# Head sums: a turn of two heads moved to the middle of the slot, and the scaling moved from GpSimd to VectorE by way of PSUM

## The chip, the cores and the metric

The kernel runs on one core of one Trainium2 chip. The metric is the device time of one launch in microseconds (us). Engines are named as in the profile: PE is TensorE, PEld its weight loads, DVE is VectorE, ACT is ScalarE, POOL is GpSimd and SP is SyncE, which here only issues DMAs.

## The reference

One transformer layer whose norms are modulated by a condition, on 8 batches (B) of 1024 tokens (P) of width 256 (D), all in fp32:

```
mod = silu(c) @ wmod                       # per batch: shift, scale, gate, twice
h   = layernorm(x) * (1 + ca) + sa
x   = x + ga * attention(h)                # 16 heads of 64; softmax(q k^T / 8) v, then w_o
h   = layernorm(x) * (1 + cb) + sb
x   = x + gb * experts(h)                  # router over 8 experts, each takes its 512 best tokens
```

The change lies in the attention alone: for each head, the weighted sum of the values is divided by the sum of the weights, the heads are set side by side, and the result is multiplied by `w_o`.

## The kernel before

The attention runs over 128 heads in all (8 batches of 16), one head a "slot" `g`; `t` is the number of the head in its batch. The order of every engine's work in a slot is written out by hand, in one loop over `g` for each engine (PE from L1231, DVE from L981, ACT from L702, POOL from L587, SP from L448); the engines wait for each other by semaphores. In slot `g` these things run woven together:

- PE computes the scores of head `g` in eight tiles of 128 keys by 1024 queries (`scores`, two pairs of matmuls into `st_ps`); the row maxima of head `g+1` (`max_tile` 0 to 7 into `max_ps`, which DVE's `reduce_max` reads); and queries and keys of head `g+2` in two halves (`project`, fill P of the bank `ms_ps`).
- ACT takes the exponential of each score tile (`exp_tile`, `prob`) and rounds it to half precision (`phi_tile`, `p_hi`); POOL computes the rest (`low`, `p_lo`). So each weight is a pair of halves, as are the values.
- PE sums head `g-1`'s values with these weights, in four pairs of query tiles (`weighted(g-1, p)`, L1176) into one bank, `pv_ps`: 128 columns of parts and the sum of the weights, for each of two query tiles.
- DVE's `collect` (L828) adds the two parts of a pair into `pv_sum` (L835) and takes the reciprocal of the sum of the weights (`pv_inv`, L836). After that PE may fill `pv_ps` with the next pair. POOL's `scale_pair` (L539) multiplies the two into `heads` (L544), later, as its own queue comes to it.

`heads` holds two heads side by side. When both are there, PE transposes them (`turn_heads`, L1098, fill T of `ms_ps`, in two halves of four query tiles) and ACT copies them to `heads_t` (`heads_turned`, L660). The first half, T(pg, 0), is turned in the even slot after the pair's second head, the second half at the start of the odd slot behind it.

The bank `ms_ps` serves all small products, one after the other: P (two per slot, read by ACT's `high` and then DVE's `lows`), V (the values of the next group of four heads, `values`, read by ACT's `value_high` and DVE's `value_low`, L814), T, O (the output projection of one query tile, `project_out`, added to `x1_sb` by DVE's `add_out`), and in a few slots H (turns of the second norm's output, `turn_h2`, t = 9 and 13), L (turns of the first norm's, `turn_norm`, t = 13, read by DVE's `modulate`) and G (router logits, t = 11 and 15). A slot with t = 0 has two V fills. `number_fills` (L129) numbers all fills in the order in which PE makes them; a fill waits until the one before is read out (`free_for`), and `filled`/`freed` turn a fill's number into a semaphore value for those who wait. O is there in all slots from t = 10 of the first batch on.

At the end of a slot PE computes the row of maxima (`max_row`), for which it waits for DVE's `negate`, and ACT and DVE copy it (`crow`) for the next slot's scores.

Of the kernel before, what the change touches and what calls it, by code (L numbers as in the profile page):

```python
# [5 lines left out]
F32 = mybir.dt.float32  # L6
# [5 lines left out]
ALU = mybir.AluOpType  # L12
# [5 lines left out]
PART = 128  # L18
# [43 lines left out]
def attention_phase(nc, k):  # L62
# [63 lines left out]
    def number(*key):  # L126
        fill_no[key] = len(fill_no)

    def number_fills():  # L129
        for i in range(2 * KT):  # L130
            number("L", 0, i)
        number("P", 0, 0)
        number("P", 0, 1)
        for f in range(4):
            number("V", 0, f)
        number("P", 1, 0)
        number("P", 1, 1)
        for g in range(G):
            if turned_early(g) is not None:
                number("T", turned_early(g), 1)  # L140
            if g + 2 < G:
                number("P", g + 2, 0)
            if routed(g):
                number("H", *routed(g), 0)
                number("H", *routed(g), 1)
            if g + 2 < G:
                number("P", g + 2, 1)
            if next_norm(g):
                number("L", next_norm(g), 0)
            if values_second(g):  # L150
                number("V", *values_second(g))
            if next_norm(g):
                number("L", next_norm(g), 1)
            if values_first(g):
                number("V", *values_first(g))
            if next_norm(g):
                number("L", next_norm(g), 2)
                number("L", next_norm(g), 3)
            if turned_late(g) is not None:
                number("T", turned_late(g), 0)  # L160
            if logits_of(g):
                number("G", *logits_of(g))
            if projected_out(g):
                number("O", *projected_out(g))
# [3 lines left out]
    with ExitStack() as ctx:  # L168
# [39 lines left out]
        neg_max = sb("neg_max", [PART, NQ], BF16)  # L208
        pv_sum = sb("pv_sum", [PART, 2, 2, N], F32)
        pv_inv = sb("pv_inv", [PART, 2, 2], F32)  # L210
# [275 lines left out]
        def _(pool):  # L486
# [51 lines left out]

            def scale_pair(g, p):  # L539
                odd = g % 2  # L540
                pool.wait_ge(pv_ev, 8 * g + 2 * p + 2)
                if not odd and g >= 2:
                    pool.wait_ge(ms_full, filled("T", g // 2 - 1, p // 2))
                nc.gpsimd.tensor_tensor(heads[:, 2 * p:2 * p + 2, odd * N:(odd + 1) * N], pv_sum[:, p % 2],  # L544
                                        pv_inv[:, p % 2, :].unsqueeze(2).to_broadcast([PART, 2, N]),
                                        ALU.mult).then_inc(head_ok, 1)

            def scale_wo(b, a):
# [38 lines left out]
            for g in range(G):  # L587
                b, t = divmod(g, H)
                for j in range(NQ):
# [4 lines left out]
                    if j == 5 and t in (6, 10) and b > 0:  # L594
                        inv_std2(b - 1, (t - 6) // 4)
                    if g > 0 and j in (1, 2):
                        scale_pair(g - 1, j - 1)
                    if g > 0 and j in (4, 5):
                        scale_pair(g - 1, j - 2)
                    if next_norm(g) and j in (4, 5):  # L600
# [16 lines left out]
                if t == 14:  # L617
                    scale_wo(b, 1)
            for p in range(4):
                scale_pair(G - 1, p)  # L620
            for a in range(2):
# [3 lines left out]
        def _(act):  # L625
# [76 lines left out]
            for g in range(G):  # L702
# [23 lines left out]
                if values_second(g):  # L726
                    value_high(*values_second(g))
                exp_tile(n + 5)
                phi_tile(n + 5)
                if next_norm(g):  # L730
# [7 lines left out]
                if next_norm(g):  # L738
                    norm_high(next_norm(g), 3)
                if turned_late(g) is not None:  # L740
                    heads_turned(turned_late(g), 0)
                exp_tile(n + 7)
# [14 lines left out]
        def _(dve):  # L757
# [70 lines left out]
            def collect(g, p, bank=pv_ps):  # L828
                m = 4 * g + p
                dve.wait_ge(pv_mm, m + 1)  # L830
                if m >= 2:
                    dve.wait_ge(head_ok, m - 1)
                src = bank[:, 0:2 * VW].rearrange("p (q w) -> p q w", q=2)
                parts = src[:, :, 0:2 * VLO].rearrange("p q (v n) -> p q n v", v=2)
                nc.vector.tensor_reduce(pv_sum[:, p % 2], parts[:, :, 0:N, :], AX.X, ALU.add).then_inc(pv_ev, 1)  # L835
                nc.vector.reciprocal(pv_inv[:, p % 2, :], src[:, :, N]).then_inc(pv_ev, 1)  # L836

            def add_out(b, a, q):
# [216 lines left out]
        def _(pe):  # L1055
# [120 lines left out]
            def weighted(g, p):  # L1176
# [7 lines left out]
                if 4 * g + p and not (last and p):  # L1184
                    pe.wait_ge(pv_ev, 2 * (4 * g + p))
                bank = tail_pv(p) if last else pv_ps
# [44 lines left out]
            for g in range(G):  # L1231
# [38 lines left out]
                if more:  # L1270
                    max_tile(g + 1, 5)
                if g > 0:
                    weighted(g - 1, 3)
# [11 lines left out]
                if next_norm(g):  # L1285
                    turn_norm(next_norm(g), 3)
                if turned_late(g) is not None:
                    turn_heads(turned_late(g), 0)
                if logits_of(g):
# [18 lines left out]
            for q in range(NQ):  # L1308
# [6 lines left out]
                mm.then_inc(tail_mm, 1)  # L1315
            pe.wait_ge(pv_ev, 8 * G)
            for a in range(2):
# [570 lines left out]
```

## Time and profile before

| | |
|---|---|
| median of 3 runs | 3626.39 us (3625.66 to 3628.04) |
| the profiled execution's own time | 3625.76 us |
| its span, first to last instruction | 3623.9 us |
| mean granted TensorE clock | 0.969 of full speed |
| busy, share of the span | PE 91%, POOL 79%, ACT 74%, DVE 63%, PEld 59% |
| DMA queues of SP | 20.6% of 16 engines' time |

Busy shares are of the whole span; the attention loop lies between 135 and 3213 us. "Idle before" is the time in which an engine stood ahead of an instruction, with what ended it. A line of the code names a helper, so that L1102 stands for every turn of heads and L1110 for every output projection. Ends of PE's matmuls are modelled, so that rows of instructions in a row overlap.

### The profile page before, as it was taken

What the parts mean: (1) busy time and instruction counts of PE and PEld (TensorE: products, weight loads), DVE (VectorE), ACT (ScalarE), POOL (GpSimd) and SP (SyncE); (2) the same over time, 40 slices, a digit from 0 to 9 for tenths busy, and PEclk for the clock granted to TensorE, in tenths of its full rate; (3) what the DMA queues carried; (4) which work ended last, traced back from release to release, by engine and by line L of the source; (5) the groups of instructions that cost most, each with busy time, mean ns of one, the idle gap of its engine ahead of it and who ended that gap; (6) DMA issues with size and microseconds to landing.
All of it is one profiled execution on the core that took longest, in us unless ns stands there. A gap on an engine that the chain in (4) does not pass through costs nothing. (4 is left out here: it accounts for less than half of the span.)

```text
span 3623.9 us, 77240 instructions
## 1 busy us (share of the span) xinstructions
PE 3302.8 (91%) x30155; PEld 2148.9 (59%) x30155; DVE 2300.2 (63%) x4535; ACT 2687.2 (74%) x2939; POOL 2850.1 (79%) x2134
## 2 busy tenths in 40 slices
PE   4899999999999999999999999999999999971787
PEld 1455666666666666666666666666666666661665
DVE  4666666666666666666666666666666666647564
ACT  2788888877888888877887788878887888840544
POOL 1698888987898879987898789887998779840554
PEclk7999999999999999999999999999999999985998
DMA  4212121222122121212122212212121212112353
GB/s 102 63 40 51 48 64 44 60 52 52 44 54 57 47 62 48 59 49 64 43 60 53 52 44 53 58 46 62 48 59 49 52 43 63 50 45 37 97 124 66
DMA packets 244243, 205.48 MB, mean 57 GB/s; under 512 B 65952, under 2 KB 238504, under 8 KB 243888
## 3 DMA queue, kind: packets, MB, share of 16 engines
q1 hardware_dynamic: 236208, 187.94, 20.6%
q0 software_dynamic: 7680, 12.72, 1.7%
q8 instruction: 233, 3.82, 0.4%
q14 instruction: 122, 1.00, 0.1%
HBM read 75.96 MB, written 23.39 MB: 27 GB/s over the span
## 5 line engine op out<-in xcount | busy, mean ns | idle before, releaser
L536 POOL TENSOR_TENSOR p_lo<-prob,p_hi 128x1024 f16<-128x1024 f32 x1020 | 2169.6, 2132 | 461.5 <-ACT p_hi L685 453.5
L822 DVE TENSOR_REDUCE row_max<-max_ps 128x1 f32<-128x512 f32 x2048 | 1314.8, 684 | 390.1 <-PE max_ps L1146 335.7
L679 ACT ACTIVATE prob<-st_ps,exp_scale 128x1024 f32<-128x1024 f32 x1024 | 1135.8, 1109 | 265.6 <-PE st_ps L1168 258.3
L685 ACT ACTIVATE p_hi<-prob 128x1024 f16<-128x1024 f32 x1024 | 1083.0, 1058 | 142.0 <-PE pv_ps L1202 86.3
L1193 PE MATMUL pv_ps<-v_all,p_hi 128*128 128x129 f16 x8144 | 628.2, 220 | 5.2 <-DVE pv_inv L836 4.5
L1146 PE MATMUL max_ps<-k_hl,q_hh 128*128 128x512 f16 x2048 | 614.0, 380 | 18.1 <-DVE row_max L822 7.9
L1168 PE MATMUL st_ps<-q_lc,k_h 128*128 128x512 f16 x2048 | 612.2, 381 | 9.1 <-ACT q_lc L644 8.4
L1161 PE MATMUL st_ps<-q_hh,k_hl 128*128 128x512 f16 x2048 | 610.6, 380 | 0.0
L1193 PEld LDWEIGHTS pv_ps<-v_all,p_hi 128*128 128x128 f16 x8144 | 507.4, 98 | 125.5 <-DVE pv_inv L836 32.7
L1202 PE MATMUL pv_ps<-v_all,p_lo 128*128 128x65 f16 x8144 | 415.3, 193 | 6.6 <-POOL p_lo L536 6.0
L1168 PEld LDWEIGHTS st_ps<-q_lc,k_h 128*128 128x128 f16 x2048 | 199.7, 98 | 255.6 <-ACT q_lc L644 20.5
L1202 PEld LDWEIGHTS pv_ps<-v_all,p_lo 128*128 128x128 f16 x8144 | 342.9, 97 | 8.4 <-POOL p_lo L536 7.9
L1146 PEld LDWEIGHTS max_ps<-k_hl,q_hh 128*128 128x128 f16 x2048 | 192.5, 98 | 236.7 <-DVE row_max L822 20.8
L1110 PE MATMUL ms_ps<-wo_sb,heads_t 128*128 128x256 f32 x944 | 263.9, 403 | 39.3 <-ACT heads_t L664 33.4
L799 DVE SCALAR_TENSOR_TENSOR qk_lo<-ms_ps,qk_hi 128x512 f16<-128x512 f32 x256 | 174.4, 681 | 186.1 <-ACT qk_hi L640 186.1
L835 DVE TENSOR_REDUCE pv_sum<-pv_ps 128x128 f32<-128x256 f32 x509 | 214.8, 422 | 121.0 <-PE pv_ps L1202 120.7
L1123 PE MATMUL ms_ps<-h_hi,w 128*128 128x512 f16 x1024 | 266.2, 383 | 18.1 <-ACT h_t L668 11.6
L806 DVE TENSOR_SCALAR q_lc<-max_ps 1x512 f16<-1x512 f32 x128 | 87.3, 682 | 226.7 <-PE max_ps L1153 226.5
L1110 PEld LDWEIGHTS ms_ps<-wo_sb,heads_t 128*128 128x128 f32 x944 | 167.2, 192 | 105.5 <-issue 72.0
L1161 PEld LDWEIGHTS st_ps<-q_hh,k_hl 128*128 128x128 f16 x2048 | 174.2, 98 | 80.1 <-issue 1.1
L544 POOL TENSOR_TENSOR heads<-pv_sum,pv_inv 128x128 f32<-128x128 f32 x512 | 206.5, 403 | 8.6 <-DVE pv_inv L836 8.6
L1123 PEld LDWEIGHTS ms_ps<-h_hi,w 128*128 128x128 f16 x1024 | 94.1, 98 | 158.2 <-ACT heads_t L664 28.7
(258 smaller groups left out, 3357.4 us busy)
## 6 DMA issues: line engine op xcount, KB each, us to landing
q_hh<-qk_hi SPq DMA_DIRECT2D x512, 64.0 KB, 2.0
k_hl<-qk_hi SPq DMA_DIRECT2D x256, 64.0 KB, 1.9
k_h<-qk_hi SPq DMA_DIRECT2D x256, 64.0 KB, 2.0
k_hl<-qk_lo SPq DMA_DIRECT2D x256, 64.0 KB, 2.1
q_lc<-qk_lo SPq DMA_DIRECT2D x256, 64.0 KB, 2.0
w_sb<-in_L_ffn_w_dram SPq DMA_DIRECT2D x16, 1024.0 KB, 6.4
w<-w_dram SPq DMA_DIRECT2D x126, 128.0 KB, 2.3
xin<-in_L_attn_inputs_dram SPq DMA_DIRECT2D x8, 1024.0 KB, 5.6
```

Of the source, the lines that this page charges most:

```text
L536: nc.gpsimd.tensor_tensor(p_lo[:, n % RP, :], prob[:, n % RB, :], p_hi[:, n % RP, :], ALU.subtract).then_inc(plo_ok, 1)
L679: nc.scalar.activation(prob[:, n % RB, :], st_ps[n % 2][:], ACT.Exp, scale=exp_scale[:, 0:1]).then_inc(exp_ok, 1)
L685: nc.scalar.activation(p_hi[:, n % RP, :], prob[:, n % RB, :], ACT.Copy).then_inc(phi_ok, 1)
L822: nc.vector.tensor_reduce(row_max[:, i, h:h + 1], max_ps[:, half_cols(h)], AX.X, ALU.max).then_inc(max_red, 1)
L835: nc.vector.tensor_reduce(pv_sum[:, p % 2], parts[:, :, 0:N, :], AX.X, ALU.add).then_inc(pv_ev, 1)
L1110: mm = nc.tensor.matmul(ms_ps[:, 0:D], heads_t[:, a * (NP // 2) + i, tile_cols(q)], wo_sb[:, a, i, :], start=(i == 0), stop=(i == NP // 2 ...
L1123: mm = nc.tensor.matmul(ms_ps[:], w16[g % 2][:, part, kt, :], rows[:, kt, half_cols(h)], start=(i == 0 and kt == 0), stop=(i == 2 and kt = ...
L1146: mm = nc.tensor.matmul(max_ps[:, half_cols(h)], q_hh[u][:, tile_cols(i)], k_hl[u][:, half_cols(h)], start=True, stop=True)
L1161: nc.tensor.matmul(st_ps[j % 2][:, half_cols(h)], k_hl[g % QB][:, tile_cols(j)], q_hh[g % QB][:, half_cols(h)], start=True, stop=False)
L1168: mm = nc.tensor.matmul(st_ps[j % 2][:, half_cols(h)], k_h1[g % QB][:, tile_cols(j)], q_lc[g % QB][:, half_cols(h)], start=False, stop=True)
L1193: nc.tensor.matmul(o, p_hi[:, (n + kb) % RP, tile_cols(q)], v_all[gi % 2][:, kb, g % HG, 0:VHI], start=(kb == 0), stop=False)
L1202: mm = nc.tensor.matmul(o[:, 0:VLO], p_lo[:, (n + kb) % RP, tile_cols(q)], v_all[gi % 2][:, kb, g % HG, 0:VLO], start=False, stop=(kb == N ...
```

## The change

Two things are changed. The first half-turn T(pg, 0) of an even slot moves, on PE, from behind the eighth tile of maxima to behind the sixth, ahead of `weighted(g-1, 3)`; on ACT its copy moves from behind `phi_tile(n+6)` to ahead of `phi_tile(n+5)`; and the numbering puts it ahead of V. And `collect` does all of the scaling on DVE: the reciprocal first, then the sum of the two parts into free columns of the same PSUM bank, then the multiply from there into `heads`. POOL's `scale_pair` and the buffer `pv_sum` are gone, and PE waits for the multiply (`head_ok`) before it fills `pv_ps` again.

```
@@ number_fills
+            if turned_late(g) is not None:
+                number("T", turned_late(g), 0)
             if values_first(g):
                 number("V", *values_first(g))
...
-            if turned_late(g) is not None:
-                number("T", turned_late(g), 0)
@@ gpsimd
-            def scale_pair(g, p):
-                odd = g % 2
-                pool.wait_ge(pv_ev, 8 * g + 2 * p + 2)
-                if not odd and g >= 2:
-                    pool.wait_ge(ms_full, filled("T", g // 2 - 1, p // 2))
-                nc.gpsimd.tensor_tensor(heads[:, 2 * p:2 * p + 2, odd * N:(odd + 1) * N], pv_sum[:, p % 2],
-                                        pv_inv[:, p % 2, :].unsqueeze(2).to_broadcast([PART, 2, N]),
-                                        ALU.mult).then_inc(head_ok, 1)
...
-                    if g > 0 and j in (1, 2):
-                        scale_pair(g - 1, j - 1)
-                    if g > 0 and j in (4, 5):
-                        scale_pair(g - 1, j - 2)
@@ scalar
                 exp_tile(n + 5)
+                if turned_late(g) is not None:
+                    heads_turned(turned_late(g), 0)
                 phi_tile(n + 5)
...
-                if turned_late(g) is not None:
-                    heads_turned(turned_late(g), 0)
                 exp_tile(n + 7)
@@ vector
             def collect(g, p, bank=pv_ps):
-                m = 4 * g + p
+                m, odd = 4 * g + p, g % 2
                 dve.wait_ge(pv_mm, m + 1)
-                if m >= 2:
-                    dve.wait_ge(head_ok, m - 1)
                 src = bank[:, 0:2 * VW].rearrange("p (q w) -> p q w", q=2)
+                total = bank[:, 2 * VW:2 * VW + 2 * N].rearrange("p (q n) -> p q n", q=2)
                 parts = src[:, :, 0:2 * VLO].rearrange("p q (v n) -> p q n v", v=2)
-                nc.vector.tensor_reduce(pv_sum[:, p % 2], parts[:, :, 0:N, :], AX.X, ALU.add).then_inc(pv_ev, 1)
                 nc.vector.reciprocal(pv_inv[:, p % 2, :], src[:, :, N]).then_inc(pv_ev, 1)
+                nc.vector.tensor_reduce(total, parts[:, :, 0:N, :], AX.X, ALU.add).then_inc(pv_ev, 1)
+                if not odd and g >= 2:
+                    dve.wait_ge(ms_full, filled("T", g // 2 - 1, p // 2))
+                dve.wait_ge(pv_ev, 2 * m + 2)
+                nc.vector.tensor_tensor(heads[:, 2 * p:2 * p + 2, odd * N:(odd + 1) * N], total,
+                                        pv_inv[:, p % 2, :].unsqueeze(2).to_broadcast([PART, 2, N]),
+                                        ALU.mult).then_inc(head_ok, 1)
@@ tensor
-                    pe.wait_ge(pv_ev, 2 * (4 * g + p))
+                    pe.wait_ge(head_ok, 4 * g + p)
...
                 scores(g, 5)
                 if more:
                     max_tile(g + 1, 5)
+                if turned_late(g) is not None:
+                    turn_heads(turned_late(g), 0)
                 if g > 0:
                     weighted(g - 1, 3)
...
-                if turned_late(g) is not None:
-                    turn_heads(turned_late(g), 0)
                 if logits_of(g):
```

## Rows read from the trace of the kernel before

**Rows 1.** Stretches: from:to, length, busy us per engine, clock, DMA share, GB/s.

```profile
135.00:3213.00 3078.00, 2963.21 (x28135) 1900.64 (x28133) 1992.44 (x3921) 2502.78 (x2706) 2655.50 (x1974) 1.00 0.21 52
1382.04:1405.00 22.96, 22.94 (x221) 14.84 (x220) 15.76 (x31) 19.06 (x21) 22.38 (x17) 1.00 0.18 42
1429.14:1452.96 23.82, 23.24 (x222) 14.77 (x221) 15.75 (x31) 19.18 (x21) 23.66 (x20) 1.00 0.17 40
1452.96:1478.08 25.12, 23.33 (x222) 14.79 (x221) 15.76 (x31) 20.02 (x23) 25.12 (x21) 1.00 0.22 58
1503.08:1527.22 24.14, 23.14 (x221) 14.73 (x220) 15.76 (x31) 20.02 (x23) 21.17 (x22) 1.00 0.32 83
```

**Rows 2.** Groups of instructions: count, busy us, mean ns, idle before, releasers.

```profile
L1110 PE MATMUL ms_ps<-wo_sb,heads_t 128*128 128x256 f32 x944 | 263.9, 403 | 39.3 <-ACT heads_t L664 33.4 <-DVEq L795 5.8
...
L544 POOL TENSOR_TENSOR heads<-pv_sum,pv_inv 128x128 f32<-128x128 f32 x512 | 206.5, 403 | 8.6 <-DVE pv_inv L836 8.6
...
L1102 PE MATMUL ms_ps<-ident,heads 128*128 128x128 f32 x504 | 77.7, 277 | 29.3 <-DVE v_all L814 27.5 <-POOL heads L544 1.8
...
L842 DVE TENSOR_TENSOR x_sb<-ms_ps,x_sb 128x256 f32<-128x256 f32 x62 | 26.3, 425 | 26.7 <-PE ms_ps L1110 26.7
```

**Rows 3.** Timeline of PE, even slot (t = 10): start, length, instruction, idle before.

```profile
1521.59 0.59 PE L1146 MATMUL max_ps<-k_hl,q_hh 128*128 128x512 f16 x2
1522.63 0.63 PE L1102 MATMUL ms_ps<-ident,heads 128*128 128x128 f32 x4 [0.45 <-DVE v_all L814]
...
1523.53 0.59 PE L1168 MATMUL st_ps<-q_lc,k_h 128*128 128x512 f16 x2
1524.68 1.10 PE L1110 MATMUL ms_ps<-wo_sb,heads_t 128*128 128x256 f32 x4 [0.56 <-ACT heads_t L664]
```

**Rows 4.** Timeline of ACT and DVE, the same slot.

```profile
1519.19 1.06 ACT L685 ACTIVATE p_hi<-prob 128x1024 f16<-128x1024 f32 x1 [0.70 <-PE pv_ps L1202]
...
1521.73 0.75 DVE L814 SCALAR_TENSOR_TENSOR v_all<-ms_ps,v_back,v_all 128x512 f16<-128x512 f32 x1 [0.86 <-ACT v_all L651]
...
1522.40 1.28 DVE L822 TENSOR_REDUCE row_max<-max_ps 128x1 f32<-128x512 f32 x2
...
1523.71 0.17 DVE L826 TENSOR_REDUCE neg_max<-row_max 128x8 bf16<-128x16 f32 x1
```

**Rows 5.** Timeline of DVE and PE, odd slot (t = 11), between pairs 2 and 3.

```profile
1540.50 1.29 DVE L822 TENSOR_REDUCE row_max<-max_ps 128x1 f32<-128x512 f32 x2
1541.70 0.41 DVE L835 TENSOR_REDUCE pv_sum<-pv_ps 128x128 f32<-128x256 f32 x1
1542.03 0.16 DVE L836 RECIPROCAL pv_inv<-pv_ps 128x2 f32<-128x2 f32 x1
...
1542.24 0.51 PEld L1193 LDWEIGHTS pv_ps<-v_all,p_hi 128*128 128x128 f16 x8 [0.26 <-DVE pv_inv L836]
...
1542.31 0.62 PE L1193 MATMUL pv_ps<-v_all,p_hi 128*128 128x129 f16 x8
```

**Rows 6.** Timeline of DVE and PEld, the same slot, between pairs 0 and 1.

```profile
1533.27 0.42 DVE L835 TENSOR_REDUCE pv_sum<-pv_ps 128x128 f32<-128x256 f32 x1 [0.31 <-PE pv_ps L1202]
...
1534.15 0.65 PEld L1193 LDWEIGHTS pv_ps<-v_all,p_hi 128*128 128x128 f16 x8
```

**Rows 7.** Timeline of DVE and PE, slot with t = 13: `lows`, turns of h2 and norm.

```profile
1583.01 0.67 DVE L799 SCALAR_TENSOR_TENSOR qk_lo<-ms_ps,qk_hi 128x512 f16<-128x512 f32 x1
...
1583.82 0.63 PE L1087 MATMUL ms_ps<-ident,x_sb 128*128 128x128 f32 x4
...
1597.15 0.66 PE L1080 MATMUL ms_ps<-ident,xin 128*128 128x128 f32 x4 [0.53 <-DVEq L795]
```

**Rows 8.** Timeline of PE, start of the weighted sums, t = 8.

```profile
1458.46 0.20 PE L1202 MATMUL pv_ps<-v_all,p_lo 128*128 128x65 f16 x1 [0.79 <-POOL p_lo L536]
```

**Rows 9.** Timeline of DVE and PE, slot with t = 0.

```profile
1670.58 0.75 DVE L814 SCALAR_TENSOR_TENSOR v_all<-ms_ps,v_back,v_all 128x512 f16<-128x512 f32 x1 [1.14 <-ACT v_all L651]
...
1670.88 0.62 PE L1193 MATMUL pv_ps<-v_all,p_hi 128*128 128x129 f16 x8
```

More of the change, by code:

```diff
@@ L208, in attention_phase @@
         neg_max = sb("neg_max", [PART, NQ], BF16)
-        pv_sum = sb("pv_sum", [PART, 2, 2, N], F32)
         pv_inv = sb("pv_inv", [PART, 2, 2], F32)
@@ L618, in _ @@
                     scale_wo(b, 1)
-            for p in range(4):
-                scale_pair(G - 1, p)
             for a in range(2):
@@ L1315, in _ @@
                 mm.then_inc(tail_mm, 1)
-            pe.wait_ge(pv_ev, 8 * G)
+            pe.wait_ge(head_ok, 4 * G)
             for a in range(2):
```

## The prediction

> **What bounds the kernel now.** I read the slice view first: TensorE (PE) is the one engine that is nearly always full. The view by stretches says how full in the attention loop: from 135 to 3213 us PE is busy for 2963 of 3078 us at the full clock, POOL for 2656, ACT for 2503, DVE for 1992 [rows 1]. So time is gained only where PE stands still, and work added to DVE costs only where PE waits for it. The chain of waits is no help here: it covers the tail of the program.
>
> Next I compared single slots (one slot is one head: eight score tiles and what is woven between them). An odd slot without extras takes 22.96 us, an even one 24.14, though each holds one turn of heads [rows 1]. The groups say what the even ones lose: 62 turns wait for DVE's `v_all`, 59 output projections for ACT's `heads_t` [rows 2]. The timeline gives the order [rows 3]: after the eighth maxima PE stands ahead of the turn, and again ahead of the projection, because all these products share one bank, `ms_ps`, and each must be read out before the next.
>
> How long is a stop? Back to back, one pair of 512-column matmuls starts 0.43 us after another though its row says 0.59 (ends are modelled), so a printed idle time is 0.16 short of the loss. The turn could have started at 1521.59 + 0.43 = 1522.02 and started at 1522.63: 0.61 lost. The projection could have started at 1523.53 + 0.43 = 1523.96 and started at 1524.68: 0.72 lost. The turn itself fills 1523.53 - 0.43 - 1522.63 = 0.47 [rows 3].
>
> **The turn in the middle.** In an even slot the fills of `ms_ps` now go P, P, T, V, O in place of P, P, V, T, O. The turn's own 0.47 is only moved.
> - T no longer waits for V. In its new place the fill before it is P(g+2,1), which `lows` has read out before `reduce_max(4)`, 1.8 us earlier (1540.50 against 1542.31 in the neighbouring slot) [rows 5], so it finds the bank free. Of the 62 slots, 7 have t = 0, where a second V stands ahead of the new place: DVE ends it at 1670.58 + 0.75 = 1671.33 while PE is there at 1670.88 [rows 9]. With the signal a stop of 0.5 stays. Gain: 55 x 0.61 + 7 x 0.1 = 34.3 us.
> - O no longer waits for T's copy. Next in line is V's low half on DVE; V starts 0.47 later, so that ends at 1521.73 + 0.75 + 0.47 = 1522.95 [rows 4]. PE gets to O at 1522.02 + 0.47 + 0.86 (scores 7) = 1523.35, 0.4 later. All 0.72 goes: 59 x 0.72 = 42.5 us.
> - ACT's copy of T (0.6) now stands ahead of `phi_tile(n+5)`, which had 0.70 idle ahead of it while it waited for weighted sum 3 [rows 4], and that ends 0.47 later still. The copy is hidden. V waits for it too: exp 5 ends at 1519.19 - 0.70 = 1518.49, the copy at 1519.1; PE came to V 2.17 (V's 1.31, scores 6) before 1521.59 and now 0.47 later, at 1519.89. Cost 0 with 0.8 of cover; without the cover V and everything behind it would shift.
>
> **The multiply on DVE.** `collect` was a reduce (0.42) and a reciprocal (0.16), and PE refilled `pv_ps` after it. Now it is reciprocal, reduce into PSUM, a wait for both, the multiply, and PE waits for that.
> - Multiply: no DVE row has this shape. Two 512-element reduces take 1.29 with an overlap of 0.08, 0.68 each; the one of 256 takes 0.42: 1.02 ns an element [rows 5]. The add out of PSUM with 256 elements takes 425 ns [rows 2], so one with 128 takes 425 - 131 = 294. Bounds: 0.16 (the two-element reciprocal) and 0.42. I take 0.29, between two rows of one slope.
> - Reduce into PSUM: DVE writes no PSUM before. Bounds: 0.27 (256 elements without the fixed part) and 0.55 (128 more elements, if reading and writing took turns). I take 0.42, the same instruction's row.
> - The wait on itself: `negate` starts at 1523.71, 0.03 after the last reduce ends (1522.40 + 1.28) [rows 4], while pairs without a wait overlap by 0.08 (1541.70 + 0.41 against 1542.03) [rows 5]. From its start the collect is 0.16 - 0.08 + 0.42 + 0.03 + 0.29 = 0.82 us against 0.34 + 0.16 = 0.50, or 0.49 where DVE is late: 0.33 more.
>
> The Trainium skill ("VectorE: DVE Perf Modes", section "The DRAIN you can't avoid") has the next Vector instruction start only once the pipeline is empty, so that a semaphore wait "costs nothing extra here". By it the lengthening would be 0.22 and the cost below some 8 us less; this case's overlap of 0.08 speaks against it.
>
> Where does PE feel the 0.33?
> - Pair 2 to pair 3. DVE is late there, coming from `lows` and `reduce_max(4)`: in an odd slot the collect runs from 1541.70 to 1542.19 and PE's weight load follows at 1542.24, with the matmul at 1542.31, when it was due [rows 5]. The margin is nil and all 0.33 is lost. In even slots T now fills 0.47 in between: cost 0, 0.14 to spare. Of 64 odd slots I take those with t = 9 (7) and t = 13 (8) as covered, where PE has other turns ahead of pair 3 or was held up before: 49 x 0.33 = 16.2 us; uncovered they would add 5.
> - Pair 0 to pair 1, in every slot. The collect starts at 1533.27 and PE's load comes at 1534.15 [rows 6]. The multiply ends at 1534.09, with 0.05 of signal 1534.14. Cost 0, margin nil: each 0.1 above my durations costs 127 x 0.1 = 13 us.
> - `lows(g+2,0)` is queued behind collect 0 and goes 0.33 later. In slots with h2 PE's turn waits for it already (1583.01 + 0.67 = 1583.68, turn at 1583.82) [rows 7]: 14 x 0.33 = 4.6 us. Elsewhere PE needs it 3 us later, and the copies on SP's queue behind it serve the head after next.
> - The norm's third turn, in 7 slots, waits for `modulate`, queued behind collect 3 [rows 7]: 2.3 us.
> - Behind collects 1 and 3 stand `reduce_max(3)`, `reduce_max(6)`, then `value_low`, which has 0.86 idle ahead of it [rows 4]: 0. Where DVE takes the layer's statistics: 1 us.
>
> Cost: 24 us.
>
> **GpSimd loses 512 x 0.40 us** [rows 2]. It isn't the bound, but it falls behind where it normalises rows: the slots with t = 7 and 8 take 23.82 and 25.12 us against 22.96 and 24.14, and PE waits for `p_lo` there (six rows of 0.8 like the one shown) [rows 1, 8]. The excess is 0.86 + 0.98 = 1.84, x 6 = 11 us. The relief of 1.6 us a slot is more than the lateness, but the slots get shorter too: I take 10, bounds 0 and 11.
>
> **Sum.** -34.3 - 42.5 + 24 - 10 = -63 us. The profiled execution took 3625.76 (span 3623.9, and 1.9 around it): 3563. The median shown is 0.6 above that execution, so 3563 stands for it too within a microsecond: 1.7% less. The expert stage after 3245 us isn't touched.
>
> **The rivals.**
> 1. A dearer DVE chain. For it: the write into PSUM, unseen so far, and two margins of nil. At both upper bounds the chain is 0.26 longer: 70 exposed waits x 0.26 = 18, pair 1 127 x 0.26 = 33, even pair 3 55 x (0.26 - 0.14) = 7: 3563 + 58 = 3621, and 3592 at half of it. Against: reads from PSUM and the reduce's slope agree.
> 2. The stop moves to the row of maxima. In the shortened even slots DVE's V low ends at 1522.95, the last reduces at 1524.15 and `negate` at 1524.35; PE is there at 1523.35 + 1.04 = 1524.39. If DVE runs 0.3 later at that place, all slots lose it: 127 x 0.3 = 38, giving 3601. Against: DVE waits for ACT there, and 0.86 of idle time swallows 0.33.
> 3. Slower. The collects hold up DVE's queue so long that PE waits in every slot, first at pair 1, then for `row_max`. With some 197 exposed waits (127 + 70) the net gain of 63 is gone when each is 0.32 longer than I say, that is a collect lengthened by 0.65, beyond both upper bounds; at 0.75 the time is 3626 + 197 x 0.1 = 3646. For it: no slack at two of four pairs. Against: DVE is busy for 15.8 of 24 us [rows 1].
> 4. The change doesn't do what it says: T stops in its new place as it did in the old (sums not ready, or the bank not free), and only O gains: 3563 + 34 = 3597. Against: the pair it turns was collected a third of a slot before.
>
> **How the numbers follow.** The forecast as worked out (3548 to 3577) 0.62; rival 1 0.18; rival 2 0.08; rival 4 0.05; rival 3 0.05; still faster than 3548 0.02. The range of 3548 to 3604 takes in rivals 2 and 4 and most of 1. A measurement of this kernel can tell a change of about 0.2% (7 us) from none. Faster 0.93, within it 0.02 (rival 1 at its end), slower 0.05.
>
> **What would show it.** Right: even slots of about 22.8 us and odd ones of 23.3; the turn's group with `v_all` as releaser in 7 cases only, the projection's without `heads_t`; `pv_ps` waiting for DVE's `heads` in odd slots only; multiply rows of 0.29 and reduce rows of 0.42; no wait for `p_lo` at t = 8. Wrong: PE idle ahead of the second pair in every slot (rival 1), ahead of `max_row` (2), of `max_ps` for `row_max` (3), or a turn still behind a stop in most even slots (4).

## The result, and the profile after

The changed kernel takes 3576.93 us (median of 4 runs, 3576.00 to 3578.55) against 3626.9 (4 runs, 3625.66 to 3628.04): a ratio of 0.9863, 95% interval 0.9846 to 0.9880, 50 us or 1.4% less. The forecast was 3563, so the direction and most of the gain came, and 14 us did not: 3576.93 lies at the upper end of the 3548 to 3577 that stood for the forecast as worked out. The profiled execution took 3576.0 us with a span of 3574.3; a summed cost below is set against 3625.76 - 3576.0 = 49.8 us.

The stretches of the changed kernel, with the columns of [rows 1] (from:to, length, busy us of PE, PEld, DVE, ACT, POOL, clock, DMA share, GB/s), lead to the place of every difference. They are, in order: the attention loop (it ends some 50 us earlier than before); an odd slot (t = 5); t = 7; t = 8; an even slot (t = 10); and t = 11.

```profile
135.00:3165.00 3030.00, 2950.91 (x28150) 1910.46 (x28149) 2121.70 (x4428) 2497.47 (x2706) 2476.53 (x1467) 1.00 0.21 53
1360.41:1383.84 23.43, 23.16 (x221) 14.76 (x222) 16.75 (x35) 19.45 (x22) 23.27 (x15) 1.00 0.17 41
1406.63:1430.51 23.88, 23.30 (x220) 14.79 (x220) 16.75 (x35) 19.45 (x22) 23.47 (x24) 1.00 0.17 40
1430.51:1453.32 22.81, 22.79 (x220) 14.93 (x221) 16.75 (x35) 19.55 (x22) 22.62 (x15) 1.00 0.21 53
1478.87:1501.67 22.80, 22.78 (x221) 14.92 (x222) 16.75 (x35) 19.55 (x22) 18.29 (x15) 1.00 0.34 88
1501.67:1528.36 26.69, 26.07 (x236) 16.98 (x236) 16.52 (x35) 20.67 (x23) 25.40 (x18) 0.96 0.15 36
```

The even slot fell from 24.14 [rows 1] to 22.80 us, 1.34 less; the plain odd slot rose from 22.96 [rows 1] to 23.43, 0.47 more; t = 8 fell from 25.12 [rows 1] to 22.81. DVE's busy time in a slot rose by 1.0 us, POOL's over the loop fell by 180. Slot by slot from one row of maxima to the next, 126 slots add up to 49.45 us less, all but 0.4 us of the difference.

The groups of the changed kernel (busy us, mean ns, then idle time before them with its releasers) that answer to [rows 2]:

```profile
L1182 PE MATMUL pv_ps<-v_all,p_hi 128*128 128x129 f16 x8144 | 628.6, 220 | 15.9 <-DVE heads L823 15.2 <-ACT p_hi L669 0.6
L1099 PE MATMUL ms_ps<-wo_sb,heads_t 128*128 128x256 f32 x944 | 261.0, 400 | 5.1 <-DVEq L779 5.1
L819 DVE TENSOR_REDUCE pv_ps<-pv_ps 128x128 f32<-128x256 f32 x509 | 209.8, 412 | 0.0
L1112 PEld LDWEIGHTS ms_ps<-h_hi,w 128*128 128x128 f16 x1024 | 94.1, 98 | 166.2 <-ACT heads_t L648 37.0 <-ACT h_t L652 18.4 <-DVE qk_lo L783 4.4
L823 DVE TENSOR_TENSOR heads<-pv_ps,pv_inv 128x128 f32<-128x128 f32 x509 | 148.4, 292 | 36.2 <-DVE pv_ps L819 1.4
L1091 PE MATMUL ms_ps<-ident,heads 128*128 128x128 f32 x504 | 75.8, 273 | 3.1 <-DVE v_all L798 3.1
```

The projection's wait for `heads_t` (33.4 us) is gone, the turn's wait for `v_all` fell from 27.5 to 3.1 us, which is the seven slots with t = 0, and a new wait stands ahead of the weighted sums: 15.2 us for DVE's multiply. Of these, 4.5 us are one wait in the last slot, where the kernel before waits 4.1 us for `pv_inv`; the other 10.7 us are 48 waits of 0.22, each short of the loss as the prediction says of printed idle times.

The even slot, PE and DVE of the changed kernel (start, length, instruction, idle before):

```profile
1499.32 0.59 PE L1135 MATMUL max_ps<-k_hl,q_hh 128*128 128x512 f16 x2
...
1500.18 0.59 PE L1157 MATMUL st_ps<-q_lc,k_h 128*128 128x512 f16 x2
1500.62 1.03 PE L1099 MATMUL ms_ps<-wo_sb,heads_t 128*128 128x256 f32 x4
1501.67 0.61 PE L1142 MATMUL max_ps<-ident_bf,neg_max 128*1 128x128 bf16 x8
...
1499.46 0.76 DVE L798 SCALAR_TENSOR_TENSOR v_all<-ms_ps,v_back,v_all 128x512 f16<-128x512 f32 x1 [0.52 <-ACT v_all L635]
1501.44 0.17 DVE L810 TENSOR_REDUCE neg_max<-row_max 128x8 bf16<-128x16 f32 x1
```

Where [rows 3] had two stops, PE now goes on at its own pace: from the eighth maxima at 1499.32 to the projection at 1500.62 lie 1.30 us, three pairs of matmuls at 0.43. DVE has read V out by 1499.46 + 0.76 = 1500.22, the 0.4 ahead of the projection that were forecast. The next limit is in sight: `negate` ends at 1501.61 and the row of maxima starts at 1501.67, so a later DVE would show there.

The odd slot (t = 11), between pairs 2 and 3, answers to [rows 5]:

```profile
1517.79 0.16 DVE L818 RECIPROCAL pv_inv<-pv_ps 128x2 f32<-128x2 f32 x1
1517.86 0.41 DVE L819 TENSOR_REDUCE pv_ps<-pv_ps 128x128 f32<-128x256 f32 x1
1518.38 0.29 DVE L823 TENSOR_TENSOR heads<-pv_ps,pv_inv 128x128 f32<-128x128 f32 x1
...
1518.72 0.45 PEld L1182 LDWEIGHTS pv_ps<-v_all,p_hi 128*128 128x128 f16 x8 [0.66 <-DVE heads L823]
...
1517.96 0.59 PE L1135 MATMUL max_ps<-k_hl,q_hh 128*128 128x512 f16 x2
1518.73 0.63 PE L1182 MATMUL pv_ps<-v_all,p_hi 128*128 128x129 f16 x8 [0.17 <-DVE heads L823]
```

PE was due at 1517.96 + 0.43 = 1518.39 and came at 1518.73: 0.34 lost, 0.06 after the multiply's end at 1518.67. That leaves 0.47 - 0.34 = 0.13 to 0.14 of the longer odd slot, which no step of the prediction has. It lies at the start of the slot, ahead of the projection P(g+2, 0). The changed kernel, PE and then ACT:

```profile
1504.47 0.60 PE L1091 MATMUL ms_ps<-ident,heads 128*128 128x128 f32 x4
...
1505.34 0.59 PE L1157 MATMUL st_ps<-q_lc,k_h 128*128 128x512 f16 x2
1506.03 1.04 PE L1112 MATMUL ms_ps<-h_hi,w 128*128 128x512 f16 x4
...
1504.38 1.10 ACT L663 ACTIVATE prob<-st_ps,exp_scale 128x1024 f32<-128x1024 f32 x1
1505.38 0.59 ACT L648 ACTIVATE heads_t<-ms_ps 128x512 f32<-128x512 f32 x1
```

And the same place in the kernel before:

```profile
1528.28 1.11 ACT L679 ACTIVATE prob<-st_ps,exp_scale 128x1024 f32<-128x1024 f32 x1 [0.26 <-PE st_ps L1168]
1529.30 0.59 ACT L664 ACTIVATE heads_t<-ms_ps 128x512 f32<-128x512 f32 x1
...
1528.52 0.60 PE L1102 MATMUL ms_ps<-ident,heads 128*128 128x128 f32 x4
...
1529.38 0.59 PE L1168 MATMUL st_ps<-q_lc,k_h 128*128 128x512 f16 x2
1529.94 1.04 PE L1123 MATMUL ms_ps<-h_hi,w 128*128 128x512 f16 x4
```

Before, ACT had 0.26 idle ahead of the exponential and copied the turn 0.78 after the turn's start; P came 0.13 later than due (1529.38 + 0.43). Now the even slot ends 1.34 earlier, ACT runs without a gap, its copy comes 0.91 after the turn's start, and P comes 0.26 late. The group above agrees: weight loads of P that wait for `heads_t` had 28.7 us of idle time and have 37.0.

### The profile page after: what moved, and what is told of

Same layout as the page of the kernel before. It is cut to its first block and busy times, and to the rows that moved or that the text cites. A ratio compares the mean times of both kernels' runs of the same rounds, so it can differ in the third digit from the quotient of the medians.

```text
span 3574.3 us, 76729 instructions
## 1 busy us (share of the span) xinstructions
PE 3289.6 (92%) x30154; PEld 2158.8 (60%) x30155; DVE 2430.6 (68%) x5047; ACT 2682.0 (75%) x2939; POOL 2669.6 (75%) x1622
## 5 line engine op out<-in xcount | busy, mean ns | idle before, releaser
L1182 PE MATMUL pv_ps<-v_all,p_hi 128*128 128x129 f16 x8144 | 628.6, 220 | 15.9 <-DVE heads L823 15.2
L819 DVE TENSOR_REDUCE pv_ps<-pv_ps 128x128 f32<-128x256 f32 x509 | 209.8, 412 | 0.0
L823 DVE TENSOR_TENSOR heads<-pv_ps,pv_inv 128x128 f32<-128x128 f32 x509 | 148.4, 292 | 36.2 <-DVE pv_ps L819 1.4
L818 DVE RECIPROCAL pv_inv<-pv_ps 128x2 f32<-128x2 f32 x509 | 84.3, 166 | 127.5 <-PE pv_ps L1191 127.1
```

The source lines that it names most:

```text
L819: nc.vector.tensor_reduce(total, parts[:, :, 0:N, :], AX.X, ALU.add).then_inc(pv_ev, 1)
L1182: nc.tensor.matmul(o, p_hi[:, (n + kb) % RP, tile_cols(q)], v_all[gi % 2][:, kb, g % HG, 0:VHI], start=(kb == 0), stop=False)
```

## The experiments

All were timed in five rounds beside the kernel before (`multiply_twice` has four runs), which took 3628.85 us in the first four experiments and 3630.14 in the last four, where it had taken 3626.9 beside the changed kernel. So differences between medians of different experiments are good to some 3 us, and the ratios are the better comparison. "Odd" and "even" below are the lengths of plain slots against the kernel before; the changed kernel has +0.48 and -1.34.

**The turn alone** (`turn_only`): T and its copy in the new place, the scaling as it was (SBUF sum, GpSimd multiply, PE waits for sum and reciprocal). The edit is shown against the changed kernel, as are all below.

```
-                nc.vector.tensor_reduce(total, parts[:, :, 0:N, :], AX.X, ALU.add).then_inc(pv_ev, 1)
...
+                nc.vector.tensor_reduce(pv_sum[:, p % 2], parts[:, :, 0:N, :], AX.X, ALU.add).then_inc(pv_ev, 1)
@@ gpsimd: scale_pair and its four calls are back
@@ tensor
-                    pe.wait_ge(head_ok, 4 * g + p)
+                    pe.wait_ge(pv_ev, 2 * (4 * g + p))
```

> The turn in the middle alone; the scaling stays on GpSimd as before. Theory A (the odd slots' lengthening of 0.48 us is 0.34 from the longer collect ahead of pair 3 and 0.14 from ACT, which comes late to the odd slot because the even one is 1.34 us shorter): even slots 22.8 us, odd slots +0.14 us against before, with the projection of queries and keys still waiting for ACT's heads_t 0.1 longer; the GpSimd wait of 6 x 0.9 at t = 8 comes back, and some more because the slots are shorter. Sum: 55 x -1.34, 62 x +0.14, no change at t = 8's wait, 0 to 10 us of new GpSimd waits: 3560 to 3570, near 3563, so faster than the changed kernel by 7 to 17 us. Rival R (the 0.14 too is DVE's: its longer collects push its queue, ACT has nothing to do with it): odd slots as before, 3551 to 3561. Rival P (GpSimd's relief is what made the turn possible: the turn now waits for its scaled heads): turns wait for heads of POOL in most even slots, 3577 or more.

Measured: 3570.30 us, ratio 0.9836 (0.9822 to 0.9849): a shade over its range. Even slots -1.34, odd +0.14: the late copy is there without any work added to DVE, so it comes from the turn part of the change. At t = 7 the slot is 1.72 to 2.97 us longer, since the turn there waits for POOL's `heads`, six times and some 2.1 us each. The group of this kernel:

```profile
L1102 PE MATMUL ms_ps<-ident,heads 128*128 128x128 f32 x504 | 76.4, 274 | 15.6 <-POOL heads L544 12.4 <-DVE v_all L814 3.1
```

Together with the slots before and behind it, t = 7 then gains between nothing and 0.3 us a batch, where the changed kernel gains 3.6. Against the whole change the turn alone is no slower and probably faster: 0.9836 (0.9822 to 0.9849) against 0.9863 (0.9846 to 0.9880), and 3574.4 against 3576.0 us in the profiled executions, though its own was the slowest of its five. What the multiply's move gives back at t = 7 and 8 it takes again ahead of pair 3 and in the slots with t = 9 and 13.

**The scaling alone** (`scale_only`): sums in PSUM and DVE's multiply, T in its old place.

```
@@ number_fills, scalar, tensor (the same move in each)
-            if turned_late(g) is not None:
-                number("T", turned_late(g), 0)
             if values_first(g):
                 number("V", *values_first(g))
...
+            if turned_late(g) is not None:
+                number("T", turned_late(g), 0)
```

> The collect on VectorE alone (sum in PSUM, multiply, PE waits for it); the turn stays where it was. Theory A: the collect ahead of pair 3 is now uncovered in even slots too: odd slots +0.34 us and not +0.48 (ACT isn't late, since the even slots are long again), even slots +0.34 us; GpSimd's relief gives 8 us. 49 x 0.34 + 55 x 0.34 + 14 x 0.3 + 7 x 0.3 - 8 = +34: 3655 to 3665, slower than before. Rival R (the 0.14 is DVE's): odd slots +0.48 us, 3662 to 3672. Rival Q (the even slots' stops behind V and T swallow the late pair 3): even slots unchanged, 3636 to 3646.

Measured: 3655.85 us, ratio 1.0073 (1.0060 to 1.0087), inside the range. Odd slots +0.34, with no 0.14 on top; even slots +0.27, since T doesn't cover pair 3 there. Slots t = 7 and 8 are 0.54 and 0.71 shorter: the relief of POOL is 0.88 and 0.98. In the profiled executions the two parts give -51.3 (turn) and +29.8 (scaling), -21.5 in sum, and together they give -49.8: T ahead of pair 3 hides the multiply in even slots (some 62 x 0.27 = 17 us), and POOL's relief takes off the loss at t = 7 (some 11 us: over t = 6 to 8 of six batches the parts give -1.0 and -5.5 us and together they give -21.3; of these 14.8 us, 12 x 0.27 are counted with the even slots).

**The sum in SBUF** (`sum_in_sbuf`): DVE multiplies from SBUF, and PE waits for sum and reciprocal only.

```
-                total = bank[:, 2 * VW:2 * VW + 2 * N].rearrange("p (q n) -> p q n", q=2)
+                total = pv_sum[:, p % 2]
@@ tensor
-                    pe.wait_ge(head_ok, 4 * g + p)
+                    pe.wait_ge(pv_ev, 2 * (4 * g + p))
```

> The changed kernel, but the sum goes to SBUF and PE waits only for the reduce and the reciprocal, not for the multiply. Theory A (PE's 0.34 ahead of pair 3 in odd slots is the wait for the multiply): pv_ps is free 0.4 us earlier, the odd slots lose 0.3 us again and the time is 3577 - 49 x 0.3 = 3562; multiply rows stay at 0.29. Rival S (two SBUF inputs make the multiply share an access with GpSimd, whose p_lo runs 2.13 us at a time): multiply rows of 0.3 to 2 us, DVE late for the row maxima, p_lo rows longer than 2.13; 3590 or more.

Measured: 3813.29 us, ratio 1.0506 (1.0492 to 1.0520), far slower: the multiply is held up. Two groups, and one multiply beside POOL's `p_lo`, of this kernel:

```profile
L824 DVE TENSOR_TENSOR heads<-pv_sum,pv_inv 128x128 f32<-128x128 f32 x512 | 641.2, 1252 | 36.3 <-DVE pv_sum L820 1.4
L1136 PE MATMUL max_ps<-k_hl,q_hh 128*128 128x512 f16 x2048 | 661.6, 383 | 173.3 <-DVE row_max L807 158.8 <-DMA q_lc<-qk_lo 5.9 <-issue 4.0
...
1413.97 1.76 DVE L824 TENSOR_TENSOR heads<-pv_sum,pv_inv 128x128 f32<-128x128 f32 x1
...
1413.45 2.13 POOL L536 TENSOR_TENSOR p_lo<-prob,p_hi 128x1024 f16<-128x1024 f32 x1 [0.30 <-ACT p_hi L670]
...
1474.63 0.29 DVE L824 TENSOR_TENSOR heads<-pv_sum,pv_inv 128x128 f32<-128x128 f32 x1
```

A multiply that starts while `p_lo` runs ends at 1415.73, 0.15 after `p_lo` (1415.58); one that meets none takes 0.29. Of the 512, 436 start while a `p_lo` runs, and each of them ends 0.14 to 0.25 us after it; of the other 76 the longest takes 374 ns. The mean is 1252 ns instead of 292, and the time comes back to PE as a wait for the row maxima that are queued behind. The Trainium skill says this of SBUF ("SBUF — State Buffer", section "SBUF: two separate sides"): a DVE instruction with two SBUF inputs and a GpSimd instruction that reads SBUF exclude each other for the whole instruction. These rows agree for DVE's side; GpSimd's `p_lo` kept its mean of 2132 ns. So the sum in PSUM isn't a detail: it is what keeps the multiply at 292 ns, and the price is that PE's bank stays taken for the multiply too. The theory under test, that the 0.34 is the wait for the multiply, can't be read from this run, since the late row maxima cover it; the third pair on GpSimd, below, tries it.

**The copy on DVE** (`copy_on_dve`): the copy of the early turn, which ACT does late in odd slots, goes to DVE.

```
@@ scalar, odd slot
-                if turned_early(g) is not None:
-                    heads_turned(turned_early(g), 1)
@@ vector, ahead of the slot's first reduce_max
+                if turned_early(g) is not None:
+                    heads_turned_early(turned_early(g))
...
+                nc.vector.tensor_copy(heads_t[:, pg % NP, half_cols(1)], ms_ps[:]).then_inc(ms_free, 2)
```

> The changed kernel, but the second half-turn's copy, at the start of an odd slot, is DVE's and no longer ACT's. Theory A (ACT comes 0.13 late to this copy, and the projection behind it waits for it): DVE is idle there, copies from 0.6 us after the turn's start, so the projection starts 0.2 us earlier than in the changed kernel and the odd slots come back from +0.48 to about +0.28: 62 x -0.2 = -12, 3565. Rival R (the 0.14 is DVE's queue, which gets 0.68 us longer): odd slots +0.5 or more, 3577 to 3590.

Measured: 3567.09 us, ratio 0.9827 (0.9814 to 0.9841). The total is near the expected one, the mechanism gave half: odd slots +0.37, 0.11 less than in the changed kernel and not 0.2. DVE of this kernel, then PE:

```profile
1501.26 0.69 DVE L827 COPY heads_t<-ms_ps 128x512 f32<-128x512 f32 x1 [1.32 <-PE ms_ps L1095]
...
1500.55 0.60 PE L1095 MATMUL ms_ps<-ident,heads 128*128 128x128 f32 x4
...
1501.42 0.59 PE L1161 MATMUL st_ps<-q_lc,k_h 128*128 128x512 f16 x2
1502.01 1.04 PE L1116 MATMUL ms_ps<-h_hi,w 128*128 128x512 f16 x4
```

DVE was waiting and started 0.71 after the turn's start, 0.20 sooner than ACT, but its copy takes 0.69 against 0.59, so P is still 0.16 late. The gain is 8.9 us between the profiled executions, 59 x 0.11 = 6.5 of it by this count; the rest fits with fewer stretches of lower clock, below.

**V first** (`v_first`): in odd slots, V stands ahead of pair 3, to cover the late collect.

```
@@ tensor, odd slots
+                    values(*values_first(g))        # ahead of weighted(g - 1, 3)
...
-                    values(*values_first(g))        # behind max_tile(g + 1, 6)
@@ scalar: value_high goes ahead of phi_tile(n + 5) likewise
```

> In the odd slots alone the value product V and the evacuation of its high half move ahead of the scores of pair 3 that follow the collect of pair 2, so that the 1.31 us of V lie between the release of pair 2's PSUM bank and its next use. Theory (the 0.34 us that the PE idles behind the multiply in 49 odd slots is the price of the late collect, and is a wait and nothing else): the idle group 'weighted <- DVE heads' (15.2 us after) goes, 49 x 0.34 = 16.6 us less, to about 3560 us (3556 to 3566). Rival (it is only the order of the exponentials on ScalarE that sets the slot: what the PE gains there it gives back, as each exponential after V is handed over later): no change or slower, 3575 to 3600; the release shows in the waits for the exponentials, and the odd slots stay 0.48 us longer than before or grow.

Measured: 3601.43 us, ratio 0.9922 (0.9908 to 0.9936). The wait went, and the time didn't. The groups of this kernel:

```profile
L1184 PE MATMUL pv_ps<-v_all,p_hi 128*128 128x129 f16 x8144 | 628.1, 220 | 6.5 <-DVE heads L825 5.8 <-ACT p_hi L669 0.6
L1137 PE MATMUL max_ps<-k_hl,q_hh 128*128 128x512 f16 x2048 | 623.2, 381 | 46.0 <-DVE row_max L808 35.9 <-DMA q_lc<-qk_lo 5.9 <-issue 4.0
```

and its odd slot t = 11, PE and then DVE:

```profile
1532.46 0.59 PE L1159 MATMUL st_ps<-q_lc,k_h 128*128 128x512 f16 x2
1533.35 0.39 PE L1137 MATMUL max_ps<-k_hl,q_hh 128*128 128x512 f16 x1 [0.29 <-DVE row_max L808]
1533.95 0.39 PE L1137 MATMUL max_ps<-k_hl,q_hh 128*128 128x512 f16 x1 [0.21 <-DVE row_max L808]
...
1532.61 1.28 DVE L808 TENSOR_REDUCE row_max<-max_ps 128x1 f32<-128x512 f32 x2
```

PE finished pair 3 some 0.97 later than in the changed kernel, so collect 3 and the row maxima queued behind it on DVE are 0.97 later, and PE finds `max_ps` not read out, twice: 1533.35 - 1532.89 = 0.46 and 1533.95 - 1533.57 = 0.38. The odd slots are 0.90 longer than before. The theory (cover the late collect) fell; the rival had the sign, but named the wrong engine: PE waits for no exponential in the loop of this kernel, and 120 times for `row_max`.

**The third pair back on GpSimd** (`third_on_gpsimd`): pair 2 alone is summed into SBUF and multiplied by GpSimd as before.

```
@@ vector, collect
+                if p == 2:
+                    if g >= 2:
+                        dve.wait_ge(head_pool, g - 1)
+                    nc.vector.tensor_reduce(pv_sum[:, odd], parts[:, :, 0:N, :], AX.X, ALU.add).then_inc(pv_ev, 1)
+                    nc.vector.reciprocal(pv_inv[:, 2 + odd, :], src[:, :, N]).then_inc(pv_ev, 1)
+                    return
@@ gpsimd, behind the fifth p_lo
+                    if g > 0 and j == 4:
+                        scale_third(g - 1)
@@ tensor, ahead of pair 3
+                    if p == 3:
+                        pe.wait_ge(pv_ev, 2 * (4 * g + p))
```

> The changed kernel with pair 2 alone collected as in the kernel before: its sum into SBUF, its multiply on GpSimd; pairs 0, 1 and 3 stay summed in PSUM and scaled by VectorE. Pair 3's matmuls then wait for the sum and the reciprocal only, some 0.33 us less. Theory (late multiply of pair 2 costs 49 x 0.34): the idle of that place goes, about 3560 us (3556 to 3568), odd slots 0.14 over before instead of 0.48, even slots unchanged at -1.34. Rival (the GpSimd relief in the slot t = 7 and t = 8 was from taking this work off it, and its multiply now locks VectorE's SBUF operations out): 3575 or more, with t = 7 and t = 8 about 0.5 to 1 us longer.

Measured: 3556.51 us, ratio 0.9796 (0.9783 to 0.9810). Odd slots +0.14 and even ones -1.34, t = 7 and t = 8 as in the changed kernel (+0.06 and -2.32): the theory to a hundredth in all plain odd slots but the six with t = 7. There PE waits 0.65 for `p_lo` in place of 0.29 and the slot stays as long, so that much of the rival holds: what is saved ahead of pair 3 is lost again to GpSimd in these six. The group of this kernel, its 4.5 us again the one wait in the last slot:

```profile
L1209 PE MATMUL pv_ps<-v_all,p_hi 128*128 128x129 f16 x8144 | 628.0, 220 | 6.1 <-DVE heads L845 4.5 <-DVE pv_inv L836 0.9 <-ACT p_hi L683 0.6
```

**Both** (`third_and_copy`), the two edits above in one kernel.

> The same, and the copy of the early turn moved from ScalarE to VectorE. Theory (the two shortfalls, the late multiply of pair 2 and the late copy of the turn, are separate): the gains add, 3577 - 16.6 - 10 = about 3550 us (3545 to 3558). Rival (both are the same stop of the odd slot seen twice, so that taking either leaves the other's): 3560 to 3567, no better than the better one of the two alone.

Measured: 3552.97 us, ratio 0.9780 (0.9767 to 0.9794), the fastest of the nine; inside the theory's range and below the rival's. Odd slots +0.03: the 0.11 of the copy comes off the 0.14 that was left. The gain over the kernel with the third pair alone is 3.5 us by the medians and 5.0 between the profiled executions, less than the 59 x 0.11 = 6.5 of the slots; one stretch of lower clock more (3 against 2, 1.6 us, below) would account for the 1.5 between the last two.

**Multiply twice** (`multiply_twice`): 512 more multiplies into a tile that nobody reads.

```
                 dve.wait_ge(pv_ev, 2 * m + 2)
+                if m >= 2:
+                    dve.wait_ge(extra_ok, m - 1)
+                nc.vector.tensor_tensor(extra[:, p % 2], total,
+                                        pv_inv[:, p % 2, :].unsqueeze(2).to_broadcast([PART, 2, N]),
+                                        ALU.mult).then_inc(extra_ok, 1)
                 nc.vector.tensor_tensor(heads[:, 2 * p:2 * p + 2, odd * N:(odd + 1) * N], total,
```

> The changed kernel with a second multiply behind every collect's first, into a scratch tile that nobody reads; the reciprocal stays before it, and the release of the PSUM bank comes with the first multiply as before, but all that VectorE does behind a collect comes 0.29 us (and up to 0.11 of wait) later. Theory (VectorE has idle time behind the collects, and only chains that start late count): the PE pays where the collect comes behind another collect's end; 512 more multiplies of 0.29 = 149 us of VectorE for 5 to 45 us of time, 3582 to 3620. Rival (VectorE is the bound and every 0.29 counts): 3577 + 149 = 3726 us.

The expectation describes the kernel wrongly in one point: as the diff shows, the extra multiply stands ahead of the one that releases the bank, so every release comes 0.21 later too. Measured: 3592.40 us, ratio 0.9896 (0.9881 to 0.9911): 149 us more of DVE cost 15.5. Collect 2 of an odd slot (t = 5) of this kernel, DVE and then PE:

```profile
1385.93 0.41 DVE L821 TENSOR_REDUCE pv_ps<-pv_ps 128x128 f32<-128x256 f32 x1
1386.43 0.29 DVE L827 TENSOR_TENSOR extra<-pv_ps,pv_inv 128x128 f32<-128x128 f32 x1
1386.64 0.28 DVE L830 TENSOR_TENSOR heads<-pv_ps,pv_inv 128x128 f32<-128x128 f32 x1
...
1386.98 0.63 PE L1189 MATMUL pv_ps<-v_all,p_hi 128*128 128x129 f16 x8 [0.34 <-DVE heads L830]
```

PE loses 1386.98 - (1386.04 + 0.43) = 0.51 where the changed kernel loses 0.32 in this slot; the rest of the odd slot's +0.24 is at pair 1, which started 8.83 us into the slot instead of 8.78. Even slots grew by 0.04. So a release 0.21 later cost PE only 0.05 at pair 1: there was a margin of 0.16 there. This execution had three stretches of lower clock fewer than the changed kernel's (below), so that the multiplies' own price is nearer to 19 us: 14.1 more by the slots, and 3 x 1.6.

## Why the prediction was right in the main, and where it was short

- **What bounds the kernel** and which stops the change takes away: right. Even slots from t = 10 of the first batch on are 1.34 shorter, where 0.61 + 0.72 = 1.33 was forecast; t = 0 gives -0.82, as forecast.
- **The multiply's price**: 292 ns (0.29 forecast), the reduce into PSUM 412 ns (0.42). The wait on itself was mis-sized: between reduce and multiply 0.11 in the odd slot above (1518.27 to 1518.38) where 0.03 was taken, so the collect takes 0.88 and not 0.82. PE still lost 0.34 and not 0.39, because before, the weight load stood 0.07 ahead of its matmul [rows 5] and now 0.01: the margin called nil was 0.05. Two small errors cancel; the term of 0.33 a slot stands, and removing it (the third pair on GpSimd) shortened the odd slots by 0.34, in 43 slots of the 49.
- **Pair 0 to pair 1**: no cost, as forecast, but "margin nil" was wrong: it was 0.16. With that, rival 1 had less for it than its 0.18.
- **`lows` and the norm's turns**: the slots with t = 9 are 0.54 longer and those with t = 13 0.80. Less the 0.13 of ACT's late copy (next point) that is 0.41 where 0.33 was forecast for the turns of h2, and 0.26 more where 0.33 was forecast for the norm's: in sum 7 x 0.41 + 7 x 0.67 = 7.6 us against 6.9.
- **ACT's copy "hidden"**: right for the copy that was moved, and the step missed the other one. Shortening even slots takes away ACT's 0.26 of idle time at the start of the odd slots, and the copy of the early half-turn comes 0.13 later: 59 x 0.13 = 7.7 us. This is the largest missing term. Present without the scaling (+0.14), absent without the move (none beside the 0.34), and all but gone with the copy on DVE.
- **T no longer waits for V**: of the 62 turns that waited, 7 still do (t = 0), as forecast. But in the first batch up to t = 9, with no O, the row of maxima stops PE instead. The changed kernel's PE at the end of the slot with t = 2, where the kernel before has no idle time ahead of that row:

```profile
166.94 0.59 PE L1157 MATMUL st_ps<-q_lc,k_h 128*128 128x512 f16 x2
168.42 0.61 PE L1142 MATMUL max_ps<-ident_bf,neg_max 128*1 128x128 bf16 x8 [0.89 <-DVE neg_max L810]
```

  That is rival 2, in 4 pairs of slots rather than in all. An even slot and the odd one behind it take 0.29 us more than before, in one pair 0.05, where 0.61 - 0.33 = 0.28 less was forecast: 3 x 0.57 + 0.33 = 2.0 us.
- **POOL's relief**: t = 8 got its 0.98; t = 7 got 0.42 of 0.86 (+0.06 where a plain odd slot has +0.48), since PE still waits for `p_lo` there, 0.29 idle in place of 0.20. That the shorter slots ahead of it are the reason fits with the whole relief where they were long, below, and was not tried by itself. The slot keeps its length within 0.01 with the third pair on GpSimd as well, which fits with GpSimd setting it. 6 x 1.40 = 8.4 us against the 10 that were taken, 1.6 short. Alone, the scaling gave 0.88 + 0.98.
- **The clock**: not in the prediction. In a few slots with router logits the granted clock is 0.94 to 0.97 of full, with some instructions at the lower level, 1.2 GHz. In the stretch of t = 11 above it is 0.96; PE there:

```profile
1523.81 1.82 PE L1083 MATMUL ms_ps<-rw_sb,h_t 128*128 128x8 f32 x15
...
1526.52 1.91 PE L1099 MATMUL ms_ps<-wo_sb,heads_t 128*128 128x256 f32 x4
```

  The projection of 1.03 to 1.13 us takes 1.91 behind the 8-column matmuls of the logits. Such a slot and the one behind it take 1.6 us longer together than the same two without the lower level: 50.04 against 48.47 in the changed kernel, for t = 11 and 12. It happened in 5 places before, in 6 after, in 3 with the copy on DVE and in 2 with the third pair on GpSimd. So one more costs 1.6 us here, and the kernels with 3 and 2 got more than their slots explain. For the third pair, 43 x 0.34 = 14.6 and 4 x 1.6 = 6.4 make 21.0, and its slots add up to 21.1 us less than the changed kernel's.

The missing terms, 7.7 + 2.0 + 1.6 + 1.6 = 12.9 us, and 0.6 of `lows` and the norm's turns, stand against the 63 - 49.8 = 13.2 that were missing in the profiled executions. The forecast's 1 us for the layer's statistics was not looked for, so the tenths of this sum prove nothing.

## What to carry to other kernels

Where two engines take turns, price a removed stop twice: once for the engine that stood, and once for every other engine whose idle time came from that stop; here ACT's 0.26 us of idle time was what kept a later copy on time. A fix that covers one late release by putting work ahead of it (V first) makes what comes behind on the releasing engine later: follow that queue to its end, and prefer to shorten the chain (the third pair on GpSimd) to hiding it. When an edit adds work to an engine with idle time, only the releases that come late count: 149 us of extra multiplies cost 15 to 19. And time the halves of a double change apart: here the turn alone did at least as well as both halves, and one multiply of four left on GpSimd did better than either (ratio 0.9796).

## What the runs showed of the hardware that was not expected

- A DVE multiply with both inputs in SBUF took between 291 and 2264 ns, 1252 in the mean, beside GpSimd's 2.13 us products; the same with one input in PSUM took 290 to 294 every time, also with POOL busy.
- A wait that is met already isn't free on DVE. Between the reduce and the multiply that waits for it there are 0.11 us in odd slots, whose collect has one wait more (for the turn), and 0.04 in even ones; two instructions without a wait overlap by 0.08. Of a row of copies the Trainium skill ("VectorE: DVE Perf Modes", section "The DRAIN you can't avoid") says that the semaphore "costs nothing extra here"; by that the three would be equal, and here they differ by 0.12 and 0.19. That the extra wait makes the 0.07 between them was not tried by itself, and with a third wait (multiply twice) the gap was 0.09, so the gap doesn't simply grow with their number.
- How many stretches of lower clock an execution has changes with the timing around the logits, without any change to PE's work there. It isn't the logits alone: with the turn alone there were 9, 3 of them in slots with t = 7, each begun at most 1.1 us after one of the six 2.1 us stops of PE that this kernel has there; behind the other three stops there was none. What decides it was not settled.
